# Linear attention: scores emptied by ScalarE, masked by GpSimd, and state products moved ahead of scores times values

## The diff under test

ScalarE copies each half of the scores from `psD` to SBUF and GpSimd sets the masked part to zero in place, instead of one VectorE multiplication by a mask. The state products and VectorE's adding up of them go ahead of scores times values, and the sums of exponentials stand ahead of both. GpSimd scales the second feature set of a tile one tile's turn later in its own queue (behind the masks). The one counter for emptied buffers becomes two, one of VectorE and one of ScalarE.

```diff
@@ gpsimd
+                    def mask(n):
+                        pool.wait_ge(a_by_act, masks.step())
+                        half = atT[:, n * HH:(n + 1) * HH, :]
+                        nc.gpsimd.affine_select(out=half, in_=half, compare_op=ALU.is_ge, fill=0.0, base=0,
+                                                pattern=[[0, HH], [1, P]], channel_multiplier=-1).then_inc(masked, 1)
...
                     def batch(b, last):
                         for t in range(NT):
+                            mask(0)
+                            mask(1)
+                            if not last or t + AHEAD - 1 < NT:
+                                scale(t + AHEAD - 1, 1)
                             if not last or t + AHEAD + 2 < NT:
                                 combine(b, t + AHEAD + 2)
                             if not last or t + AHEAD < NT:
-                                scale(t + AHEAD)
+                                scale(t + AHEAD, 0)
@@ tensor
-                    def a_take():
-                        pe.wait_ge(a_free, A_.step())
+                    def a_take(act_empties=False):
+                        if before_last[0] is not None:
+                            free, count = before_last[0]
+                            pe.wait_ge(free, count)
+                        before_last[0] = before_last[1]
+                        if act_empties:
+                            before_last[1] = (a_by_act, by_act.step())
+                        else:
+                            before_last[1] = (a_by_dve, by_dve.step())
+                        A_.step()
                         return psD[:, (A_.pos - 1) % 2, :]
...
                             for n in range(2):
                                 ps = a_take()
+                                for hh in range(n * HH, (n + 1) * HH):
+                                    c = (hh - n * HH) * P
+                                    last = nc.tensor.matmul(ps[:, c:c + P], feat[:, k, 1, hh].rearrange("p g f -> p (g f)"),
+                                                            wide(v1[:, k], hh), start=True, stop=True)
+                                a_give(last)
+                            state_next = by_dve.now()
+                            for n in range(2):
+                                ps = a_take()
+                                pe.wait_ge(masked, ats.step())
                                 if n == 0:
-                                    a_all(1 + more)
+                                    pe.wait_ge(a_by_dve, states[0])
                                 for hh in range(n * HH, (n + 1) * HH):
                                     c = (hh - n * HH) * P
                                     last = nc.tensor.matmul(ps[:, c:c + P], atT[:, hh, :], wide(v1[:, k], hh),
...
                             if turns:
                                 turn(t + AHEAD + 1)
-
-                            for n in range(2):
-                                ps = a_take()
-                                for hh in range(n * HH, (n + 1) * HH):
-                                    c = (hh - n * HH) * P
-                                    last = nc.tensor.matmul(ps[:, c:c + P], feat[:, k, 1, hh].rearrange("p g f -> p (g f)"),
-                                                            wide(v1[:, k], hh), start=True, stop=True)
-                                a_give(last)
+                            states[0] = state_next
                             if more:
                                 project(t + AHEAD, 1)
                                 values(t + AHEAD)
-                            a_all(2 + more)
+                            a_all(more)
@@ scalar, after the copies to qfT and kfT
+                            for n in range(2):
+                                act.wait_ge(a_full, A_.step())
+                                nc.scalar.copy(atT[:, n * HH:(n + 1) * HH, :],
+                                               psD[:, (A_.pos - 1) % 2, :].rearrange("p (h t) -> p h t", t=P)).then_inc(a_by_act, 1)
+                            A_.step(4 + 2 * more)
@@ vector
-                            for n in range(2):
-                                ps = a_get()
-                                a_done(nc.vector.tensor_tensor(atT[:, n * HH:(n + 1) * HH, :], ps.rearrange("p (h t) -> p h t", t=P),
-                                                               upper[:].unsqueeze(1).broadcast_to([P, HH, P]), ALU.mult))
+                            A_.step(2)
                             if more:
                                 shift(t + AHEAD, 0)
                             if turns:
                                 normal(b, t + AHEAD + 1)
+                            if not end or t + AHEAD - 1 < NT:
+                                sums(t + AHEAD - 1, 1)
                             for n in range(2):
-                                if n == 0 and (not end or t + AHEAD - 1 < NT):
-                                    sums(t + AHEAD - 1, 1)
+                                ps = a_get().rearrange("p (h c) -> p h c", c=P)
+                                new, old = (state[:, (t + 1 - i) % 2, n * HH:(n + 1) * HH, :] for i in range(2))
+                                if t == 0:
+                                    a_done(nc.vector.tensor_copy(new, ps[:, :, 0:DV]))
+                                else:
+                                    a_done(nc.vector.tensor_tensor(new, old, ps[:, :, 0:DV], ALU.add))
+                            for n in range(2):
                                 o = a_get().rearrange("p (h c) -> p h c", c=P)
...
                             for n in range(2):
                                 if not end or t + 1 < NT:
                                     clamp(t + 1, n)
-                                ps = a_get().rearrange("p (h c) -> p h c", c=P)
-                                new, old = (state[:, (t + 1 - i) % 2, n * HH:(n + 1) * HH, :] for i in range(2))
-                                if t == 0:
-                                    a_done(nc.vector.tensor_copy(new, ps[:, :, 0:DV]))
-                                else:
-                                    a_done(nc.vector.tensor_tensor(new, old, ps[:, :, 0:DV], ALU.add))
```

More of the change, by code:

```diff
@@ L971, in build @@
             wf = sb("wf", [P, 2, H1, FD])
-            upper = sb("upper", [P, P])
             rows = sb("rows", [P, 2, 2 * NACC, D])
@@ L984, in build @@
             yT = sb("yT", [P, NJ, P])
-            a_full, a_free, t_full, t_free = sem("a_full"), sem("a_free"), sem("t_full"), sem("t_free")
+            a_full, t_full, t_free = sem("a_full"), sem("t_full"), sem("t_free")
+            a_by_dve, a_by_act, masked = sem("a_by_dve"), sem("a_by_act"), sem("masked")
             w_full, w_free = sem("w_full"), sem("w_free")
-            l_in, l_setup, ones_set = sem("l_in"), sem("l_setup"), sem("ones_set")
+            l_in, l_setup = sem("l_in"), sem("l_setup")
             gathered = [sem(f"gathered{k}") for k in range(2)]
@@ L1024, in _ @@
                 def _(pool):
-                    sc, adds = Tally(), Tally()
-                    nc.gpsimd.memset(atT[:, 0, :], 1.0).then_inc(ones_set, 1)
+                    sc, adds, masks = Tally(), Tally(), Tally()
                     nc.gpsimd.memset(v1[:], 1.0).then_inc(l_setup, 1)
                     nc.gpsimd.memset(state[:], 0.0).then_inc(l_setup, 1)
[L1029 to L1032, removed]
+                    pool.wait_ge(l_setup, 2)
                     def add_up(ins):
@@ L1047, in combine, with scale @@
                         pool.sem_inc(combined, 1)
[L1049 to L1055, removed]
+                    def scale(t, s):
+                        f = feat[:, t % 2, s].rearrange("p h g f -> p (h g) f")
+                        pool.wait_ge(summed, sc.step())
+                        nc.gpsimd.tensor_tensor(f, f, den[:, t % 2, s].unsqueeze(2).broadcast_to([P, 2 * H1, FD]), ALU.mult
+                                                ).then_inc(scaled, 1)
+                    def mask(n):
[3 more added lines that the diff above has]
+                                                pattern=[[0, HH], [1, P]], channel_multiplier=-1).then_inc(masked, 1)
                     def first():
@@ L1059, in first @@
                             combine(0, t)
-                        scale(0)
+                        scale(0, 0)
+                        scale(0, 1)
                         combine(0, AHEAD + 1)
-                        scale(1)
+                        scale(1, 0)
                     def batch(b, last):
                         for t in range(NT):
+                            mask(0)
+                            mask(1)
+                            if not last or t + AHEAD - 1 < NT:
+                                scale(t + AHEAD - 1, 1)
                             if not last or t + AHEAD + 2 < NT:
@@ L1075, in _ @@
                     A_, T_, W_, f_, r_ = Tally(), Tally(), Tally(), Tally(), Tally()
-                    def a_take():
```

(24 more changed lines are left out.)

## The computation

```python
def _feature_map(t, K):                       # 16 heads, 64 features
    f = jnp.einsum('hdf,bhld->bhlf', K, t)
    feats = jnp.concatenate([softmax(f), softmax(-f)], axis=-1)
    return jnp.maximum(feats, 1e-12)
qf = _feature_map(heads(x @ Wq), Kq)
kf = _feature_map(heads(x @ Wk), Kk)
kv = jnp.cumsum(kf[:, :, :, None, :] * v[..., None], axis=2)
o = jnp.einsum('bhlf,bhldf->bhld', qf, kv)
z = jnp.einsum('bhlf,bhlf->bhl', qf, jnp.cumsum(kf, axis=2)) + EPS
y = (o / z[..., None]).transpose(0, 2, 1, 3).reshape(...)
return y @ Wo
```

## Baseline

| | |
|---|---|
| time, median of 3 | 2182.42 us (2181.95 to 2195.81) |
| profiled execution: time, span | 2186.7 us, 2185.0 us |
| busy in the span: PE, DVE, ACT, POOL | 77%, 68%, 38%, 24% |
| busy in 1400 to 1600 us (linear attention): PE, DVE, ACT, POOL | 177.55, 166.22, 86.78, 71.88 of 200 us |
| granted TensorE clock in that stretch | 0.99 |

### One profiled run, no edit

One profiled execution on the slowest core, in us unless ns is written; L12 is line 12 of the kernel. 1 busy time (PEld: TensorE's weight loads), 2 busy tenths in 40 slices (PEclk: granted clock), 3 DMA queues, 4 the chain that ended last, 5 costly groups with the idle time before them and its releaser, 6 DMA issues. The chain is left out here.

```text
span 2185.0 us, 28216 instructions
## 1 busy us (share of the span) xinstructions
PE 1682.9 (77%) x11077; PEld 1104.2 (51%) x11077; DVE 1489.1 (68%) x2323; ACT 829.4 (38%) x1410; POOL 533.3 (24%) x378
## 2 busy tenths in 40 slices
PE   2688877787787872753388988889889898899777
PEld 1233333333233321543177777777777777778522
DVE  3677678777867736321778888888888888887232
ACT  0154544445354560100244434444334444343222
POOL 4001100110010110474223333333333233332000
PEclk9799998999999995755699999999999999999877
DMA  2515202110310001454000000000000000000000
GB/s 84 126 40 161 44 15 77 29 22 15 82 41 19 1 1 33 106 121 99 5 5 11 11 11 10 6 11 11 11 11 6 11 11 11 6 1 1 4 19 19
DMA packets 91728, 71.41 MB, mean 33 GB/s; under 512 B 26545, under 2 KB 84274, under 8 KB 89298
## 3 DMA queue, kind: packets, MB, share of 16 engines
q1 hardware_dynamic: 85458, 64.43, 11.2%
q0 software_dynamic: 6144, 5.25, 1.6%
HBM read 45.17 MB, written 24.30 MB: 32 GB/s over the span
## 5 line engine op out<-in xcount | busy, mean ns | idle before, releaser
L527 ACT ACTIVATE probs<-psS 128x512 f32<-128x512 f32 (+3 forms) x768 | 346.2, 492 | 356.1 <-PE psS L442 351.4
L567 DVE TENSOR_REDUCE row_max<-psD 128x1 f32<-128x128 f32 (+7 forms) x512 | 367.6, 753 | 129.0 <-PE psD L362 123.4
L1054 POOL TENSOR_TENSOR feat<-feat,den 128x2048 f32<-128x2048 f32 x64 | 231.8, 3622 | 645.1 <-DVE den L1340 645.1
L361 PE MATMUL psD<-k_stack,q_stack 127*128 127x512 bf16 (+3 forms) x768 | 226.2, 352 | 95.3 <-DVE row_max L567 66.3
L333 POOL TENSOR_SCALAR_AFFINE_SELECT probs<-probs 128x512 f32<-128x512 f32 x128 | 85.1, 665 | 707.7 <-ACT probs L527 707.7
L442 PE MATMUL psS<-q_stack,k_stack 128*128 128x512 bf16 (+3 forms) x768 | 244.3, 344 | 13.5 <-ACT probs L527 10.8
L1184 PE MATMUL psD<-v,atT 128*128 128x128 f32 x1024 | 193.9, 281 | 49.6 <-DVEq L1332 46.8
L1184 PEld LDWEIGHTS psD<-v,atT 128*128 128x128 f32 x1024 | 154.6, 194 | 70.3 <-DVEq L1332 52.5
L1235 ACT ACTIVATE feat<-feat 128x2048 f32<-128x2048 f32 x64 | 122.4, 1913 | 147.2 <-DVEq L1333 146.9
L1187 PE MATMUL psD<-state,qfT 128*128 128x128 f32 x896 | 173.2, 275 | 0.0
L457 PE MATMUL psO<-probs,v_aug 128*32 128x512 f32 (+3 forms) x1536 | 170.7, 517 | 1.0 <-POOL probs L333 0.9
(11 more groups left out here) (193 smaller groups left out, 2771.1 us busy)
## 6 DMA issues: line engine op xcount, KB each, us to landing
q_stack<-q_parts SPq DMA_DIRECT2D x48, 192.0 KB
k_stack<-k_parts SPq DMA_DIRECT2D x48, 192.0 KB
y_sums<-xe SPq DMA_DIRECT2D x16, 512.0 KB, 5.9
rows<-y_sums SPq DMA_DIRECT2D x128, 64.0 KB, 1.9
q_parts<-parts SPq DMA_DIRECT2D x4, 768.0 KB, 3.7
k_parts<-parts SPq DMA_DIRECT2D x4, 768.0 KB, 3.5
x_rows<-xe SPq DMA_DIRECT2D x4, 768.0 KB, 4.0
wg<-in_L_ffn_w_gate SPq DMA_DIRECT2D x16, 192.0 KB, 2.6
```

The lines of the kernel that those rows point to most:

```text
L361: nc.tensor.matmul(ps[:, k0:k1], q, k_stack[0:P - 1, hd, k0:k1], start=True, stop=k1 < w)
L527: nc.scalar.activation(probs[:, n % (LAG + 1), j, 0:w], psS[:, (S_.pos - 1) % 3, 0:w], ACT.Exp, scale=SCALE).then_inc(exp_done, 1)
L567: d_done(nc.vector.reduce_max(row_max[:, i:i + 1], ps[:, 0:(qt + 1) * P], AX))
L1054: nc.gpsimd.tensor_tensor(f, f, den[:, t % 2, s].unsqueeze(2).broadcast_to([P, 2 * H1, FD]), ALU.mult).then_inc(scaled, 1)
```

## Timing with the edit

The kernel now needs 4.4% more time.

The changed kernel takes 2280.87 us (median of 4 runs, 2279.54 to 2283.57) against 2182.18 us of the kernel before (also the median of 4), a ratio of 1.0441 (95% interval 1.0405 to 1.0477): 98.7 us slower, outside the predicted range. The linear attention alone explains it. From its first transpose to the first one of the feed-forward it took 2056.8 - 1093.9 = 962.9 us before and takes 2155.0 - 1093.3 = 1061.7 us after.

What follows compares the result with a forecast made beforehand. The prediction took TensorE's chain through the two score buffers, about 30 us per tile, as the bound. The new order adds 2.75 us in about 26 tiles, 71 us, minus 4 for first tiles: 2249 us, range 2218 to 2272.

Steps and rivals of the forecast that it cites:

- Neither engine is full; TensorE's chain through two buffers sets the period: Linear attention: TensorE and VectorE take turns over two score buffers; TensorE's chain through them sets about 30 us per tile.
- The rival, that VectorE's queue sets the period: Linear attention: 32 tiles x 2.45 us less, about 2104 us; chance of faster by over 1%: 0.08.
- The half that waits for the projection's buffer now has little work before it, and the value halves must wait for the state addition behind the sums: Linear attention: second state half has 1.9 us before it; about 4.0 us pass before the first value half.
- The two value halves take 2 x 3.67 us, as before: Scores times values, per tile: 2 x 3.67 us within the 11.45 us to the next projection, instead of 8.70.
- the 67 us forecast (71 less 4): Linear attention, whole loss: 71 us more over about 26 tiles, minus 4 for the first tiles of batches.
- 2.75 us more per tile, 71 us in all: Linear attention: the same projection comes after 11.45 us instead of 8.70, 2.75 us more in each of about 26 tiles.
- The first tile of a batch gains about 1 us: First tile of a batch, without products with the state: short value halves, about 1 us gained, minus 4 in all.

## Looking back

### Why the prediction was half right: the waits were forecast, the clock was not

The forecast was 2249 us (2218 to 2272), and 2280.87 us were measured. The main cause of the 98.7 us of loss is the new order of products. TensorE writes eight products per tile into two buffers in turn, and each waits until the product two places earlier has been emptied. With the state products ahead, TensorE stands 3.1 us and then 1.8 us in a tile, and behind these waits its clock is halved for about 3.3 us in most tiles (granted clock 0.51). With the new order alone, and the masking left on VectorE, the kernel took 2280.41 us, as with the whole change (2280.87). With the masking moved alone it took 2181.12, as before (2182 to 2184).

Point by point:

- *Neither engine is full; TensorE's chain through two buffers sets the period.* Right. Moving the masking alone took VectorE from 166 to 149 busy us in 200 and left the tile at 30.08 us. The rival, that VectorE's queue sets the period and the kernel falls to about 2104 us, was wrong.
- *The half that waits for the projection's buffer now has little work before it, and the value halves must wait for the state addition behind the sums.* Right. About 4.0 us were forecast from the freeing of that buffer to the first value half; 3.88 us were measured (1508.64 to 1512.52). With the sums put behind the state additions the second wait was gone and the kernel took 2224.72 us.
- *The two value halves take 2 x 3.67 us, as before.* This step failed. They took 8.87 us (1512.52 to 1521.39), because the granted clock was 0.51 for 3.3 us of them. The 3.67 us had been read from a stretch at a clock of 1.00, and the forecast put it behind two new idle stretches without asking whether the clock would hold there; it put the cost of the clock at nothing. When the waits were filled with idle matmuls (products that nobody uses) the clock stayed at 1.00, the two halves took 7.25 us, the tile 32.50 instead of 34.13 us, and the kernel 2240.90 us. By these medians the clock costs about 2280.87 - 2240.90 = 40 us, and the waits alone about 2240.90 - 2183.53 = 57 us. The 57 us stand against the 67 us forecast (71 less 4), and they come from the waits that it named; the clock came on top.
- *2.75 us more per tile, 71 us in all.* Right in kind, a little high. At full clock a tile takes 32.50 - 30.08 = 2.42 us more, a little less than forecast; as made, it takes 34.13 - 30.08 = 4.05 us more.
- *The first tile of a batch gains about 1 us.* Right in direction. From one residual addition to the next, the first tiles of the later batches took 30.1 to 31.1 us before, 30.56 after, and 28.93 with the waits filled. The gain was there and the clock took most of it.

The two levels of the clock are also what the Trainium skill states in "TensorE: Matmul & The Clock Gate", section "What's actually happening". Its section "HAM oscillation — how this bites in real kernels" describes a loop in which a wait comes back in every pass and throttles TensorE in every pass, so that the loss is paid each time. There the wait is for DMA; this trace shows the same with waits for VectorE, 1.63 us in each tile that took 34.13 us instead of 32.50.

With the changed kernel's sums moved behind the state additions, which takes away the second wait, and the wait of 3.1 us filled with idle matmuls, the kernel took 2184.87 us, a ratio of 1.0000 (0.9978 to 1.0022). What lowers the clock in some tiles and not in others stays open: with the wait of 3.1 us alone it fell in about half of the steady tiles, and whether the second wait of 1.8 us alone would lower it was not tried.

### What to carry to other kernels

Where two buffers go round between engines, look at what TensorE does between a product and the one two places later: that work covers the emptying, and reordering the products changes it even when no work is added. A busy engine is not the limit until a wait for it ends last: VectorE gave up 17 us in 200 and nothing moved. And when a change adds idle stretches to TensorE, matmul times taken from a stretch at full clock are a lower bound for those behind the waits.

### What the runs showed of the hardware

Two waits of 3.1 and 1.8 us, with 2.1 us of matmuls between, lowered TensorE's clock in most tiles of the changed kernel; in the tile whose windows were read it fell only 1.4 us after the matmuls had begun again. With the sums moved behind the state additions, which leaves only the wait of 3.1 us, it fell in about half of the steady tiles; in one of these (1452 to 1460 us) it fell during the wait and stayed low for 6 us and more. Idle matmuls of 2.84 and 1.73 us in the two waits kept it up, at no cost in time: the tile took 32.50 us, as the changed kernel's own tiles did in which the clock stayed up.

VectorE's clamp of the features and GpSimd's work stretch when they meet. Before the change the clamp that began at 1508.10 us, while GpSimd was scaling (1506.04 to 1509.66), took 2.65 us; the next one, at 1511.27, took 1.21 us. GpSimd's first addition of gathered rows, begun at 1509.62 during the longer clamp, took 1.71 us. After the change they no longer meet: the clamp takes 1.22 us in the mean (1.89 before) and the addition 0.72. The Trainium skill ("SBUF — State Buffer", section "🔬 SBUF: two separate sides") states that VectorE and GpSimd share one pair of ports, which GpSimd's instructions and some of VectorE's lock for their whole length, so that the other engine's instruction waits. The durations here agree. In the kernel before, this reached the path a little: the first state addition stood behind the stretched clamp, and the second projection waited 0.56 us for it in a tile (13.5 us in all from 1200 to 2000 us). With the masking moved alone, clamp and wait stayed (13.6 us). In the changed kernel that wait is gone, since the state additions now stand ahead of the clamp.
